# Order of weight signs and group means in an RWKV-plus-ternary-FFN kernel on eight cores

**Profile.** How to read it: one execution, slowest core, us unless ns; L and a number is a source line. 1 busy time by engine, 2 the same in 40 slices (tenths; PEclk the granted TensorE clock), 3 DMA queues, 4 the chain that set the end, 5 groups by cost and what they waited for, 6 DMA issues and landing times.

```text
span 193.0 us, 2414 instructions; the slowest of 8 cores (191.0 to 193.0 us)
## 1 busy us (share of the span) xinstructions
PE 174.3 (90%) x744; PEld 122.7 (64%) x752; DVE 173.6 (90%) x265; ACT 132.8 (69%) x208; POOL 42.4 (22%) x50
## 2 busy tenths in 40 slices
PE   1998999999999955999679999999999999999990
PEld 1792468687844424857447677777778667887780
DVE  1598899999989899999989999999999899897874
ACT  3419634986583459889968999999999898334300
POOL 1110060356240020010210314050404052133020
PEclk9999999999999995599958999999999999999998
DMA  5999999994349950026988296979645475929314
GB/s 123 255 284 349 306 334 369 269 301 138 110 130 240 286 213 0 8 101 215 267 281 256 93 354 211 361 265 289 210 89 185 90 239 93 267 79 252 54 54 163
DMA packets 13934, 39.48 MB, mean 205 GB/s; under 512 B 1633, under 2 KB 1633, under 8 KB 13794
## 3 DMA queue, kind: packets, MB, share of 16 engines
q1 hardware_dynamic: 9170, 25.18, 41.9%
q0 software_dynamic: 4752, 14.16, 26.0%
HBM read 24.12 MB, written 1.05 MB: 130 GB/s over the span
## 4 chain that ended last, share of the span: by engine, by line
PE 55%; ACT 19%; issue 10%; DVE 9%; DMA 3%; POOL 1%; POOLq 1%; another core or an unknown queue 0%; ACTq 0%; DVEq 0%
PE bank L550 17%; PE bank L519 10%; PE bank L574 8%; PE bank L525 6%; PE bank L487 4%; PE bank L468 4%; ACT q_scale L731 3%; PE bank L593 3%; ACT q_abs L709 3%; DMA wv<-hid_sq 2%; ACT hf L758 2%; ACT q_sign_first L719 2%; ACT h2f L840 1%; ACT diag L804 1%; ACT q_sign_last L719 1%
## 5 line engine op out<-in xcount | busy, mean ns | idle before, releaser
L550 PE MATMUL bank<-h,wq_gu 128*128 128x512 f32 x240 | 62.1, 406 | 0.1
L550 PEld LDWEIGHTS bank<-h,wq_gu 128*128 128x128 f32 x240 | 45.0, 190 | 9.6 <-DMA wq_gu<-q_abs 0.5
L731 ACT ACTIVATE q_scale<-bank 128x512 bf16<-128x512 f32 x48 | 28.7, 597 | 16.0 <-PE bank L468 10.7
L574 PE MATMUL bank<-wq_proj,hid_s 128*128 128x512 f32 x128 | 37.9, 438 | 1.2 <-ACT q_scale L731 1.2
L574 PEld LDWEIGHTS bank<-wq_proj,hid_s 128*128 128x128 f32 x128 | 25.0, 198 | 5.7 <-DMA wq_proj<-q_abs 1.3
L519 PE MATMUL bank<-h,kvr_hi 128*128 128x512 f32 x72 | 19.4, 405 | 0.0
L468 PE MATMUL bank<-q_abs,group_mean 128*128 128x512 bf16 x40 | 16.2, 405 | 3.2 <-ACT q_scale L731 2.8
L1332 POOL DMA_DIRECT2D wq_gu<-q_abs x14 | 8.4, 600 | 47.6 <-DVE q_abs L1012 41.1
L963 DVE CUSTOM_DVE_ANT_0 wmod_sb<-wmod_sb,c_silu 128x512 f32<-128x512 f32 x24 | 16.3, 696 | 0.6 <-DMA wmod_sb<-in_wmod_t 0.5
L468 PEld LDWEIGHTS bank<-q_abs,group_mean 128*128 128x128 bf16 x48 | 4.9, 102 | 17.3 <-issue 15.8
L519 PEld LDWEIGHTS bank<-h,kvr_hi 128*128 128x128 f32 x72 | 13.5, 188 | 3.1 <-ACT kvr_hi L737 0.2
(11 more groups left out here) (102 smaller groups left out, 283.3 us busy)
## 6 DMA issues: line engine op xcount, KB each, us to landing
raw<-in_blocks SPq DMA_DIRECT2D x14, 512.0 KB, 4.6
wq_gu<-q_abs POOLq DMA_DIRECT2D x14, 512.0 KB, 3.6
wmod_sb<-in_wmod_t SPq DMA_DIRECT2D x12, 512.0 KB, 10.5
raw_more<-in_blocks SPq DMA_DIRECT2D x10, 512.0 KB, 6.3
wq_proj<-q_abs POOLq DMA_DIRECT2D x7, 512.0 KB, 3.8
kvr_raw<-in_w_kvr SPq DMA_DIRECT2D x2, 768.0 KB, 14.5
ssq<-hid_sq POOLq DMA_DIRECT2D x6, 256.0 KB, 4.7
wv<-hid_sq POOLq DMA_DIRECT2D x6, 256.0 KB, 4.9
```

The costliest lines, as they stand in the source:

```text
L550: mm = nc.tensor.matmul(bank[UP_BANKS[n % 3]][:], wq_gu[:, gu_place(j), k, g, :], h2[:, part, k, :], start=(part == 0 and k == 0), stop=(p ...
L574: mm = nc.tensor.matmul(bank[t][:], hid_s[:, j % RING_HID, part, t * P:(t + 1) * P], wq_proj[:, j // 2 % RING_PROJ, j % 2, :], start=(j == ...
L731: nc.scalar.activation(q_scale[:, (q + 1) % RING_SCALE, piece * PIECE:(piece + 1) * PIECE], bank[MEAN_BANK][:], ACT.Copy).then_inc(mean_re ...
```

**Starting point.**

- time, median of 3 runs (lowest to highest): 194.49 us (193.59 to 194.84)
- the profiled execution: its time, and its span: 194.79 us, 193.0 us
- spans of the eight cores: 191.0 to 193.0 us
- busy, of the span: TensorE matmul, VectorE, ScalarE, GpSimd: 90%, 90%, 69%, 22%
- chain that ended last, by engine: PE 55%, ACT 19%, issue 10%, DVE 9%, DMA 3%

**Reference program.**

```python
mod = (_silu(c) @ wmod).reshape(8, 6, 1, -1)
sa, ca, ga, sb, cb, gb = (mod[:, i] for i in range(6))
ga = (2 * (ga >= 0) - 1) * jnp.maximum(jnp.abs(ga), 0.25)     # gb in the same way
h = _layernorm(x) * (1 + ca) + sa
x = x + ga * attn(h)
h = _layernorm(x) * (1 + cb) + sb
return x + gb * ffn(h)

def attn(x):                      # k, r, v = x @ Wk.T, x @ Wr.T, x @ Wv.T
    ...                           # w = exp(clip(k)); w[:, 0] *= exp(time_first)
    num = decay * num + w_t * v_t           # a scan over the tokens
    den = decay * den + w_t
    ...                           # wkv = num / (den + 1e-6)
    return (_sigmoid(r) * wkv) @ Wo.T

def ternary_quant(w):             # groups of 64, in bf16
    scale = jnp.clip(jnp.mean(jnp.abs(w_g), axis=-1, keepdims=True), 1e-08, None)
    return jnp.clip(jnp.round(w_g / scale), -1, 1) * scale

def ffn(x):                       # hidden width 2048
    gate, up = jnp.split(x @ ternary_quant(w_gate_up).T, 2, axis=-1)
    return rms_norm(_silu(gate) * up) @ ternary_quant(w_proj).T
```

**Change tried.** Four things. The order in which ScalarE copies means in the loop's tiles j = 1 and 2 is moved forward by one piece. The ring of scales has six places and not four. Signs of blocks 5, 6 and 7 (and the magnitude of 7) are made in the attention part, so that ScalarE's steps in the loop begin with the magnitude of block 8; tiles in SBUF are placed anew, since the sign tile no longer shares the place of `wo_raw`. Blocks 0 and 1 are signed in bf16 and copied wide by DMA, and VectorE's order around the second layer norm changes accordingly.

```diff
 RING_GU = 6
 RING_Q = 8
-RING_SCALE = 4
+RING_SCALE = 6
 RING_HID = 4
...
 LAST_BY_DMA = NJ - 3
-PLACED = (0, 1, N_BLOCKS - 1)
+PLACED = (N_BLOCKS - 1,)
 PIECES = 3
...
 PIECES_BEFORE = 2 * (ATTN_BLOCKS + 1)
-STEPS_BEFORE = 2 * (ATTN_BLOCKS + 1) + 1
+STEPS_BEFORE = 2 * MORE_FROM
...
         with ExitStack() as early:
             wo_raw = keep("wo_raw", [P, KD, D], F32, early)
-        q_sign_last = keep("q_sign_last", [P, 2, BLOCK], BF16)
         sg = keep("sg", [P, 2, T], F32)
+        hid = keep("hid", [P, 2, T], F32)
...
             keep("rw_again", [P, KD, T], F32, early)
         xn2 = keep("xn2", [P, TT, D], F32)
-        h2f = keep("h2f", [P, KD, HALF], F32)
+        with ExitStack() as early:
+            h2f = keep("h2f", [P, KD, HALF], F32, early)
         hid_s = keep("hid_s", [P, RING_HID, 2, T], F32R)
-        hid = keep("hid", [P, 2, T], F32)
         hid_sq = keep("hid_sq", [P, RING_SQ, T], F32)
...
         q_abs = keep("q_abs", [P, RING_Q, BLOCK], BF16)
         q_sign = keep("q_sign", [P, 2, BLOCK], BF16)
+        q_sign_last = keep("q_sign_last", [P, 2, BLOCK], BF16)
         q_scale = keep("q_scale", [P, RING_SCALE, BLOCK], BF16)
...
                     act.wait_ge(kvr_filled, 3)
                     act.wait_ge(h_lo_ready, KD)
-                if q == ATTN_BLOCKS:
-
-                    act.wait_ge(y_filled, TT)
                 nc.scalar.activation(sign_block(q), raw_block(q), ACT.Sign).then_inc(sign_ready, 1)
...
             abs_and_sign(3)
             abs_and_sign(4)
-            magnitude(5)
+            abs_and_sign(5)
+            abs_and_sign(6)
             take_mean(2, 0)
-            magnitude(6)
+            abs_and_sign(7)
             take_mean(2, 1)
...
                 if n == 0:
                     take_mean(4, 0)
-                else:
-                    sign_of(5)
                 for k in range(KD):
...
             for j in range(NJ):
                 pieces = [divmod(p, 2) for p in pieces_beside(j)]
+                if j == 1:
+                    pieces = pieces[2:] + [divmod(p, 2) for p in pieces_beside(2)][:1]
+                if j == 2:
+                    pieces = pieces[1:]
                 steps = list(beside(j, STEPS_BEFORE, 2 * N_BLOCKS))
...
                 if j == GATE_BESIDE:
                     take_gate(1, gate_rows, MEAN_BANK)
-                for q, piece in pieces[0:1] if j > 1 else ():
+                for q, piece in pieces[0:1] if j > 0 else ():
                     take_mean(q, piece)
...
                 if j > 0:
                     square(j - 1)
-                for q, piece in pieces[2:3]:
+                for q, piece in pieces[1:2] if j == 1 else pieces[2:3]:
                     take_mean(q, piece)
...
             clamp_scale(1)
+            mask(0)
             modulation(SB[3])
+            signed(0)
             rest(1)
-            edge(1)
             residual(0)
...
             stats_2(1)
             variance(TT, TT + 2)
-            mask(0)
+            edge(1)
             modulation(CB[0], 1.0)
             row_shift(0)
+            value(1)
             modulation(CB[1], 1.0)
-            signed_in_place(0)
-            value(1)
+            mask(1)
             modulation(CB[2], 1.0)
-            mask(1)
+            signed(1)
             modulation(CB[3], 1.0)
...
             split_h2_lo(0)
             row_shift(1)
-            signed_in_place(1)
             clamp_scale(2)
...
             value(2)
             mask(2)
+            signed(2)
             split_h2_lo(1)
-            signed(2)
             rest(3)
...
             def widen(q):
                 dst = quantized_place(pool, q)
-                pool.wait_ge(signed_ready, unit_of(q) - 1)
+                pool.wait_ge(signed_ready, unit_of(q) + 1)
                 nc.gpsimd.dma_start(dst, abs_block(q)).then_inc(wq_landed[q % RING_Q], 16)
...
                 pool.wait_ge(prod_done, 3 + k // 3)
                 nc.gpsimd.tensor_tensor(wo_raw[:, k, :], wo_raw[:, k, :], gate_rows[:], ALU.mult).then_inc(wo_scaled, 1)
+            widen(0)
             root(2, TT, TT + 2)
+            widen(1)
             root(3, TT + 2, 2 * TT)
```

**After the run.** The kernel now needs 0.68% more time.

The changed kernel took 195.91 us (median of 21 runs) beside 194.49 us for the kernel before (21 runs on the same chips): ratio 1.0068, 95% interval 1.0043 to 1.0092. It is a little slower.

What follows compares the result with a forecast made beforehand. It took the kernel to be bound where the second layer norm hands over to the FFN loop. VectorE's chain 1.7 us sooner plus 1.2 us of clock made 2.9 us: 194.5 - 2.9 = 191.6 us, between 189.4 and 193.7.

Steps and rivals of the forecast that it cites:

- The step that failed: From the second layer norm into the FFN loop: what is won before about 100 us should be carried to the end.
- VectorE's savings: VectorE's chain up to the first projection block's copy ends sooner by 0.6 + 0.5 + 0.6 = 1.7 us.
- The narrow signs of blocks 0 and 1: Signs in bf16 free about 1.06 us of VectorE, of which 0.6 us counted before the second row shift.
- The sign taken from between ScalarE's normalize and columns: Block 5's sign leaves the chain after the second normalize, where it lay for 0.94 us; 0.5 us counted.
- The sign of block 2: Made before the last low halves, it takes another 0.6 us out of VectorE's way to block 3.
- a wait for a mean would go: TensorE's 1.76 us wait for a mean not yet copied disappears with the new order, moving TensorE to its next wait.
- TensorE's next wait: The 1.25 us wait for the projection block's copy ends when VectorE's chain does, 1.7 us sooner.
- 1.2 us back through the clock: With less idling TensorE's clock recovers sooner; 1.2 us, estimated from the mean clock of 0.84 from 86 to 100 us.
- The rival named in the forecast: Block 0's DMA copy lands microseconds late for the first FFN tile, about 196.5 us; slower by over 1% had 0.06.

Runs made afterwards that it cites:

- signs late: Changed kernel with the signs of blocks 5 to 7 and the magnitude of 7 made where they were before; 195.05 us, ratio 1.0056 to the kernel before.
- means late: Changed kernel with ScalarE's order of means in tiles j = 1 and 2 as before, all else kept; 196.40 us, ratio 1.0082 to the kernel before.
- small loads: Changed kernel and kernel before, loads from block 12 on cut to 128 of 1,024 columns; ratios to the kernel before with whole loads 0.994 and 0.9999.

**Why the prediction was wrong.**

The forecast was 191.6 us, between 189.4 and 193.7; the changed kernel took 195.91 us, beside 194.49 us before. The main cause: VectorE's stream of quantized weights has little slack in this loop (busy 29.62 of 30 us in the changed kernel), and it reaches TensorE through DMA copies that share 16 DMA engines with loads of raw weights (in the slowest core GpSimd's queue took 27.5% of the engines' time, SyncE's 41.8%). The change put the stream and TensorE's first down tile about 1.1 us ahead, but beside the loads the copies land late, by an amount that differs from core to core, and the loop took the gain back: from the first down tile to the last matmul the mean core needed 89.6 and 90.3 us in two traces of the changed kernel, and 89.0 us before. With seven eighths of the bytes of the loads from block 12 on taken away, that stretch is 89.3 us in both kernels, and the changed kernel's mean core is 1.4 us faster than that of the kernel before treated likewise (mean span 190.09 beside 191.51 us). With whole loads the mean core gains nothing (191.3 to 191.7 beside 191.4 us), the eight spans have a standard deviation of 1.2 to 1.4 us where it was 0.64, and the slowest core, which is the time, comes 0.3 to 0.7% later.

- The step that failed: the forecast carried what is won before about 100 us to the end in full. In one trace of the changed kernel, the five cores whose weight load waited only 1.1 to 2.0 us for the copy of the first projection block waited 1.2 to 2.2 us again about 18 us later, for a pair of copies that took 6.0 to 6.9 us to land; the three cores that had waited 2.7 to 4.4 us had copies of 3.1 to 4.8 us there and no wait. With the loads of raw weights held back for two more signs, the first copy landed in 3.2 us in seven of eight cores and the first down tile came 1.4 us sooner still, but then all eight cores waited 0.7 to 2.0 us for that later pair, and the time stayed (ratio to the kernel before 1.0056).
- VectorE's savings were forecast at 1.7 us up to the first projection block. That term was mis-sized: the block's copy was issued 1.1 to 1.2 us sooner on average. The narrow signs of blocks 0 and 1, counted at 0.6 us, gave 0.75 to 0.85: with these two blocks written at full width again the copy went out that much later. The sign taken from between ScalarE's normalize and columns, counted at 0.5, gave 0.1 to 0.2, for with that sign (and the two behind it) put back into its place the copy still went out 1.0 us sooner than before. The sign of block 2, counted at 0.6, was not taken back alone; little is left for it.
- The forecast said that the wait for a mean would go and that TensorE's next wait, for the first projection block, would end when VectorE's chain does. The first half was right (1.76 us became 0.24). The second half held for the mean core, whose first down tile came 1.1 us sooner, and failed core by core: the wait ends when the copy has landed, and 3.6 to 6.8 us passed from issue to use (4.4 to 5.6 before), where the forecast had in effect one fixed length. In the kernel before, two waits for means, of 1.76 and 0.64 us in most cores, covered most of it. With the new order of means alone put into the kernel before, every core waited 1.8 to 2.9 us for the copy instead, and the last matmul ended where it had (118.70 and 118.69 us after the attention's projection).
- A late copy was not just a wait. TensorE makes a mean in the middle of that down tile, and VectorE's next clamp needs it. In a late core VectorE stood 2.05 us for it and its next copies left 2.3 us later than in a core whose copy was in time; its last matmul ended 3.3 us behind that core's.
- The forecast gave 1.2 us back through the clock. By the granted clock, TensorE spent a mean of 7.7 us at half clock in the 22 us behind the attention's projection in either trace of the changed kernel, and 9.4 us before: there it went as forecast. In the 30 us behind these, about 90 to 120 us, it spent 1.7 and 2.1 us, and 0.9 us before. Together that is 9.4 and 9.8 us beside 10.2, so that little came back.
- The rival named in the forecast, that the first block's copy would come some microseconds too late for the first FFN tile, did not happen: the first FFN tile started 0.2 and 0.4 us later on the mean core, the first whole up tile 0.6 to 0.7 us sooner, and with blocks 0 and 1 written in place again the kernel was no faster (ratio 1.0087, 1.0042 to 1.0133). That the rival's 196.5 us lies near the measured time is luck.
- The sum was made on one core, and that core was not like the others. The 1.25 us wait for the first projection block and the clock of 0.84 are core 0's: in that trace the weight load waited at most 0.3 us for this copy in six of eight cores, and the granted clock from 86 to 100 us was 1.00 in the other seven. The time is that of the slowest of eight, and the forecast had no term for cores that drift apart.

No part taken back alone brought the gain: with the signs late the ratio was 1.0056, with the means late 1.0082, with blocks 0 and 1 in place 1.0087, none of them clearly apart from the changed kernel's 1.0068. The ring of six scale places and the new placing of tiles were not taken back alone. What stays open: whether the copies are held up in the core's own DMA engines or by the other cores' reads of the same memory, since the small loads took away both (with the loads held back, one core's copy took 4.4 us although none of its own loads was in flight until the last 0.2 us, and with small loads five cores' copies still took 4.0 to 4.5 us); the part of the spread that stayed with small loads (0.89 us, or 1.10 with three slower runs, beside 0.61); and a wait of about 2 us for the last gate-up block, which met the slowest core in the changed kernel's first trace, one or two cores in several others, and one core of the kernel before with small loads; no load of raw weights was in flight in these cores by then, and it makes up 0.2 us of each of the two means of 89.6 and 90.3 us.

The page "DMA: Bandwidth & Descriptors" of the Trainium skill, section "Queues, rings and completion order", says that each DMA engine takes turns between the queues that have work, a packet at a time. The runs agree as far as they go: the copy on GpSimd's queue took 3.2 us from issue to use in seven of eight cores where SyncE's loads were held back, and up to 7.45 us where they were not.

**What to carry to other kernels.**

When an engine's wait is removed, ask which wait lies under it, and take the length of a transfer there, as well as the wait itself and the clock, as a range over all cores and not from one. A chain that ends in DMA copies keeps a gain only as far as every later copy lands in time as well; a run with nearly empty loads prices in one step what the other transfers cost. On eight cores, read the spread of the spans beside their mean: a change can leave the mean core alone and still lose.

**What the runs showed of the hardware.**

The same 1,024-column copy (bf16 read, fp32 written, both in SBUF, a second copy 0.77 us behind it) needed 3.15 to 3.3 us from issue to first use in seven of eight cores where the loads were held back (4.4 us in the eighth), and 3.6 to 7.45 us in the runs with loads beside it.

Waits of like length did unlike things to TensorE's clock: in one trace of the changed kernel with small loads a wait of 1.80 us for the copy left it at 2.4 GHz (granted clock 1.00 before and after), and in another core one of 1.41 us was followed by 1.2 GHz for a while (0.60 and 0.55 in two stretches of 2 us). The page "TensorE: Matmul & The Clock Gate" of the Trainium skill, section "HAM oscillation — how this bites in real kernels", tells of a DMA wait that sends the clock to half for the work behind it; a wait of 4.09 us for the copy in one core of the changed kernel, with a granted clock of 0.52 and 0.50 in the two stretches of 2 us behind it, agrees.
